# Routed expert rows: added to their tokens' rows in DRAM by scatters of the expert stage, instead of gathered by the routed sum

## The chip, the core and the metric

The kernel runs on one core of a Trainium2 chip. The core has five engines that work side by side and are ordered only by semaphores: TensorE (PE in the profile, its weight loads PEld), VectorE (DVE), ScalarE (ACT), GpSimd (POOL) and SyncE (SP), which here only issues DMAs. Sixteen DMA engines move data between DRAM and the on-chip memory. The metric is the device time of one execution in microseconds (us), lower is better.

## What is computed

A block of two transformer-like layers on x of shape 4 x 1024 x 256, so T = 4096 tokens of D = 256 columns. What matters here is the mixture of experts in its middle:

```python
# x = x + cross-attention(layernorm(x), context)
logits = h @ router_w + router_b                    # h = layernorm(x), 8 experts
topk_p, topk_i = top_k(softmax(logits), 2)
topk_p = topk_p / sum(topk_p)
combine = sum(one_hot(topk_i, 8) * topk_p)          # two weights a token
moe = 0
for e in range(8):
    moe += combine[..., e] * expert_ffn(h, w1[e], b1[e], gate[e], w2[e], b2[e])
shared = expert_ffn(h, sw1, sb1, sgate, sw2, sb2) * sigmoid(shared_weight)
x = x + layernorm(moe + shared) * ln_g + ln_b
# then a long convolution of layernorm(x), and x + layernorm(x) @ sign(W).T
```

Each token's row of `moe` is the weighted sum of the outputs of its two experts.

## The kernel before

The program has five stages one after the other, each a block in which every engine has its own list of instructions; between two blocks all engines meet.

**`attend`** (0 to about 369 us) works on 8 groups of 512 tokens. Its queries take a round trip through DRAM (`qx_d`) in SyncE's queue. It normalises each group's rows into `h2`, stores them to `h2_d`, finds each token's two experts (`top2`), counts rows per expert (`place`) and lets GpSimd scatter each row twice into `xs_d`, where every expert has a region of its own. It also keeps the two weights per token in `wts` and the places in `slots`, and writes tables (`tab`) that say, for each of MT = 39 tiles of TR = 256 rows, which expert it belongs to and where it starts. Experts' weights are loaded to `wf` meanwhile; those of expert 0 are split here.

**`experts`** (369 to 840 us) runs the 39 tiles through a software pipeline: in step i the engines transpose tile i + 1, make the first matrix product and the gelu of tile i, and the second product of tile i - 1. Matmuls are done in float16 pairs (high and low part). TensorE: transposes, 48 matmuls (`e_xh`, `e_xl` by `ws`) in four pairs of column blocks, then 48 more (`e_gh`, `e_gl` by `ws`). ScalarE: `e_xh`, then eight gelus `e_gel`. VectorE: `e_xl`, twice `e_gh` and `e_gl`, then two `e_yo`, which SyncE stores as plain rows to `ys_d`. `expert(engine, i)` reads the tile's expert from `tab` into a register; TensorE does it for the first and again for the second group of matmuls. GpSimd splits the weights of experts 1 to 7 into `ws`, three operations a chunk and eight chunks an expert, then four chunks of the shared expert (`sw`), then clears 86 semaphores. TensorE waits at `w_in` until a tile's expert is split. The helper `paired` writes a few steps out and lets the others run in a hardware loop of two steps a turn. Behind its loop VectorE turns `slots` into places in `ys_d` (`yslots`) and prepares the shared expert's scales.

**`combine`** (840 to 1043 us) takes 16 pairs of 128 tokens through the shared expert, in the same kind of pipeline. Per step GpSimd gathers four times 128 rows (`c_yk` from `ys_d`, by `c_ix`) and computes two small chains (`c_ve`, `c_nb`, `c_rs`, `c_nb`: the inverse deviations of two layer norms) and `c_x`; ScalarE scales the second row (`c_u`); VectorE adds the first (`c_v`), multiplies and adds `c_z` and `c_x` into x, takes statistics, makes `c_gl`, then `c_y`, the sum with the shared expert, and its statistics (`c_st`, `c_mv`). ScalarE normalises it (`c_z`). The Toeplitz blocks for the next stage are loaded by SyncE in its last steps.

**`convolve`** and **`project`** (1043 to 1163 us) don't change.

The lines by which a tile's rows leave the expert stage and come back:

```python
# experts, VectorE, then SyncE
dve.scalar_tensor_tensor(yo[:, 1 - b, t], bank_y[1 - b][t][:, 0:D], 1.0 / WS, bias, ALU.mult, ALU.add)
sp.dma_start(g["ys_d"][bass.ds((i - 1) * TR, TR), :]..., yo[:, 1 - b])
# combine, GpSimd
for t in range(G2):
    for k in range(2):
        pool.indirect_dma_start(out=yk[:, b, k, t], out_offset=None, in_=g["ys_d"][:, :],
                                in_offset=bass.IndirectOffsetOnAxis(ap=ix[:, b, t, k:k + 1], axis=0))
```

## Time and profile before

| | us |
|---|---|
| median of 3 runs | 1165.75 |
| lowest and highest | 1165.01, 1167.41 |
| the profiled execution | 1164.68 |
| its span, first to last instruction | 1162.9 |

| stretch of the span | us | TensorE busy | VectorE | ScalarE | GpSimd |
|---|---|---|---|---|---|
| attention, 0 to 330 | 330 | 296.0 | 167.2 | 144.8 | 128.7 |
| experts, 400 to 800 | 400 | 386.3 | 222.6 | 162.0 | 153.2 |
| combine, 860 to 1010 | 150 | 109.8 | 110.9 | 93.1 | 123.3 |
| convolve, 1043 to 1118 | 75 | 44.9 | 23.2 | 33.7 | 1.5 |

The profile is of one execution. A timeline row gives the start in the span, the length, the engine (with a q: its sequencer or queue), the line, the operation, what it writes and reads, how many instructions the row merges, and in brackets how long the engine had been idle and what ended that. TensorE's clock is one of two, 1.2 or 2.4 GHz; the granted clock is given as a share of the higher one.

### The profile page before, as it was taken

The numbers are of one execution on the slowest core, as the hardware profiler recorded it, in microseconds if no ns is written. First come the engines' busy times: TensorE is split into PE (matmuls) and PEld (weight loads), VectorE is DVE, ScalarE is ACT, GpSimd is POOL, SyncE is SP. The second block draws the span as 40 slices with busy tenths as digits, with TensorE's granted clock in tenths as the row PEclk, the third lists the DMA queues.
The fourth block names the chain that finished last, engine by engine and source line by source line (L and its number), as shares of the span: only waits on it lengthen the run. The fifth ranks groups of instructions, "written<-read, shape, count | busy, mean of one in ns | idle before, by whom it ended". The sixth has DMA issues, their size and how long they took to land. (4 is left out here: it accounts for less than half of the span.)

```text
span 1162.9 us, 28084 instructions
## 1 busy us (share of the span) xinstructions
PE 946.5 (81%) x9160; PEld 712.6 (61%) x9161; DVE 629.9 (54%) x1460; ACT 510.3 (44%) x930; POOL 496.1 (43%) x632
## 2 busy tenths in 40 slices
PE   5899999999861799999999999999677777526555
PEld 3456555565640688888888888888665455325444
DVE  4454665634324566667545444444347777743257
ACT  2453554534310434343434343434256656645435
POOL 4223754423435999999400000000068888730034
PEclk9786999968655899999999999999988788768879
DMA  6654567644225311111111111111142323639923
GB/s 181 185 176 126 178 223 237 207 140 142 74 73 181 129 38 54 36 54 36 54 36 54 36 54 36 54 36 46 37 139 89 101 79 109 221 132 386 423 87 116
DMA packets 100058, 139.50 MB, mean 120 GB/s; under 512 B 9885, under 2 KB 86072, under 8 KB 95770
## 3 DMA queue, kind: packets, MB, share of 16 engines
q1 hardware_dynamic: 91714, 119.92, 30.8%
q0 software_dynamic: 6144, 16.79, 4.4%
q10 hardware_dynamic: 2136, 1.97, 0.5%
q8 instruction: 36, 0.59, 0.2%
q14 instruction: 28, 0.23, 0.1%
HBM read 97.93 MB, written 40.71 MB: 119 GB/s over the span
## 5 line engine op out<-in xcount | busy, mean ns | idle before, releaser
L1334 ACT ACTIVATE e_gel<-bank,e_gbt,e_gst 128x256 f32<-128x256 f32 x312 | 159.0, 560 | 70.0 <-PE bank L1301 70.0
L1313 PE MATMUL bank<-ws,e_gh 128*128 x624 | 170.4, 273 | 15.0 <-issue 9.0
L1299 PE MATMUL bank<-e_xh,ws 128*128 128x256 f16 x624 | 171.5, 275 | 0.3 <-DVE e_xl L1355 0.3
L1300 PE MATMUL bank<-e_xl,ws 128*128 128x256 f16 x624 | 171.1, 274 | 0.0
L1301 PE MATMUL bank<-e_xh,ws 128*128 128x256 f16 x624 | 171.1, 274 | 0.0
L1314 PE MATMUL bank<-ws,e_gh 128*128 x624 | 170.4, 273 | 0.0
L1315 PE MATMUL bank<-ws,e_gl 128*128 x624 | 170.1, 273 | 0.0
L609 ACT ACTIVATE p<-bank 77x512 f32<-77x512 f32 x128 | 75.2, 591 | 149.1 <-PE bank L964 147.4
L559 POOL DMA_INDIRECT xs_d<-h,sc x64 | 63.2, 988 | 139.1 <-DVE sc L779 123.6
L1569 POOL MEMSET c_mhalf<- 128x2 f32 x1 | 0.1, 99 | 273.2 <-POOLq L1221 273.2
L1364 DVE TENSOR_TENSOR e_gl<-e_gel,e_gh 128x1024 f16<-128x1024 f32 x78 | 111.2, 1426 | 2.7
L1362 DVE CAST e_gh<-e_gel 128x1024 f16<-128x1024 f32 x78 | 67.4, 864 | 82.2 <-ACT e_gel L1334 81.9
L1326 ACT ACTIVATE e_xh<-bank 128x512 f16<-128x512 f32 x39 | 23.3, 597 | 201.7 <-PE bank L1286 201.7
L1554 POOL DMA_INDIRECT c_yk<-ys_d,c_ix x64 | 78.5, 1227 | 25.8 <-issue 16.9
L1373 DVE SCALAR_TENSOR_TENSOR e_yo<-bank,e_b 128x256 f32<-128x256 f32 x78 | 29.5, 419 | 102.9 <-PE bank L1315 102.9
L1313 PEld LDWEIGHTS bank<-ws,e_gh 128*128 128x128 f16 x624 | 61.0, 98 | 32.1 <-issue 25.4
L786 DVE TENSOR_REDUCE mx<-bank 128x4 f32<-128x308 f32 x128 | 54.9, 470 | 44.7 <-PE bank L1046 44.1
L1260 POOL TENSOR_TENSOR ws<-e_w,ws 128x512 f16<-128x512 f32 x56 | 74.3, 1326 | 4.7
L1299 PEld LDWEIGHTS bank<-e_xh,ws 128*128 x624 | 61.1, 98 | 18.6 <-issue 7.7
L1777 PE MATMUL bank<-toe,v_hc 128*32 128x128 f16 x1536 | 32.7, 259 | 47.1 <-ACT v_hc L1750 25.5
L1301 PEld LDWEIGHTS bank<-e_xh,ws 128*128 x624 | 61.4, 98 | 7.6
L1314 PEld LDWEIGHTS bank<-ws,e_gh 128*128 128x128 f16 x624 | 61.0, 98 | 7.8
(237 smaller groups left out, 2062.4 us busy)
## 6 DMA issues: line engine op xcount, KB each, us to landing
toe<-toe_d SPq DMA_DIRECT2D x32, 1024.0 KB, 13.6
wf<-in_w SPq DMA_DIRECT2D x16, 1024.0 KB, 10.1
e_xr<-xs_d SPq DMA_DIRECT2D x39, 256.0 KB, 2.7
ys_d<-e_yo SPq DMA_DIRECT2D x39, 256.0 KB, 2.2
q<-qx_d SPq DMA_DIRECT2D x32, 192.0 KB
xa<-in_x SPq DMA_DIRECT2D x8, 512.0 KB, 4.2
qx_d<-qh SPq DMA_DIRECT2D x32, 128.0 KB
x<-in_x SPq DMA_DIRECT2D x8, 512.0 KB, 4.9
```

Source lines behind the costliest of these rows:

```text
L609: act.activation(p32[:, (i * NU + n) % XB], bank_s[n % 2][0:L, :], ACT.Exp, scale=QK_SCALE / PSC).then_inc(p_ex.sem, 1)
L1260: pool.tensor_tensor(out=parts[:, 1], in0=w64[:, :], in1=parts[:, 0], op=ALU.subtract).then_inc(w_lo.sem, 1)
L1299: pe.matmul(out, wh, xh[:, b, k], start=k == 0, stop=False)
L1300: pe.matmul(out, wh, xl[:, b, k], start=False, stop=False)
L1301: m = pe.matmul(out, wl, xh[:, b, k], start=False, stop=k == KD - 1)
L1313: pe.matmul(out, gh[:, 1 - b, f, at], wh, start=f == 0, stop=False)
L1314: pe.matmul(out, gh[:, 1 - b, f, at], wl, start=False, stop=False)
L1315: m = pe.matmul(out, gl[:, 1 - b, f, at], wh, start=False, stop=f == NF - 1)
L1334: act.activation(gel[:, f // 4, f % 4], bank_u[f // 2 % 2][:, (f % 2) * TR:(f % 2 + 1) * TR], ACT.Gelu, bias=gbt[:, b, f:f + 1], scale=gst ...
L1362: dve.tensor_copy(gh[:, b, part], gel[:, c]).then_inc(g_h.sem, 1)
L1364: dve.tensor_tensor(gl[:, b, part], gel[:, c], gh[:, b, part], ALU.subtract).then_inc(g_l.sem, 1)
L1554: pool.indirect_dma_start(out=yk[:, b, k, t], out_offset=None, in_=g["ys_d"][:, :], in_offset=bass.IndirectOffsetOnAxis(ap=ix[:, b, t, k:k ...
```

## The change

The expert stage weighs its own rows and adds them up in DRAM, so that the routed sum finds one finished row per token in `ysum_d`.

- `attend` appends four columns to every scattered row (DX = 260): the token's number, its first expert, its second weight and the difference of the first and the second. Rows that fill up a tile carry the number of a spare row behind the tokens. It stores zeros over all of `ysum_d` (T + 256 rows), in SyncE's queue behind the Toeplitz weights, and computes the shared expert's sigmoid (`sgs`) itself.
- `experts`: `weigh` takes a tile's row numbers (`e_ix`) and the weight of each row (`e_wt`) out of the extra columns; `e_yo` is multiplied by it; `put` on GpSimd adds the 256 rows to `ysum_d` with two indirect DMAs, each pair after the landing of the pair before. The rows, the numbers and the weights lie in rings of RY = 8 tiles. The store to `ys_d` and the index arithmetic behind the loop go. The loops are written out on all engines, and TensorE keeps the register of a tile's expert for its second group of matmuls (`chosen`). The semaphore clears stay at the end of GpSimd's list.
- `combine`: a plain load of `c_yk` by SyncE, between those of `c_xr` and `c_x`, takes the place of the gathers; `c_ix`, `c_u` and `c_v` go, and `c_y` adds `c_yk` directly.

```diff
+DX = D + 4
+RY = 8
...
+                sp.dma_start(g["ysum_d"].rearrange("(k p) n -> p k n", p=P), zt.unsqueeze(1).to_broadcast([P, NT + TR // P, D])).then_inc(kept_st.sem, 16)
...
+                ch(dve.tensor_tensor(w1[:, :], eg[:, :], w0[:, :], ALU.mult))
+                ch(dve.tensor_copy(h2[:, i % 2, :, D], tok[:, i * GT:(i + 1) * GT]))
+                ch(dve.tensor_copy(h2[:, i % 2, :, D + 1], tif[:, :, 0]))
...
+                ch(dve.tensor_copy(h2[:, i % 2, :, D + 2], w1[:, :]))
+                ch(dve.tensor_tensor(h2[:, i % 2, :, D + 3], w0[:, :], w1[:, :], ALU.subtract))
...
-                if exists(i - 1, count):
-                    wait(sp, y_d, y_d.at(i - 1, TR // P), True)
-                    sp.dma_start(g["ys_d"][bass.ds((i - 1) * TR, TR), :].rearrange("(t p) n -> p t n", p=P), yo[:, 1 - b]).then_inc(y_st[1 - b].sem, 16)
...
+            def put(i):
+
+                wait(pool, y_f, y_f.at(i, TR // P))
+                wait(pool, acc, acc.at(i, 0))
+                for t in range(TR // P):
+                    pool.indirect_dma_start(out=g["ysum_d"][:, :], out_offset=bass.IndirectOffsetOnAxis(ap=ix[:, i % RY, t:t + 1], axis=0),
+                                            in_=yo[:, i % RY, t], in_offset=None, compute_op=ALU.add).then_inc(acc.sem, 16)
...
+                put(e - 1)
...
+            for i in range(E - 1, count):
+                put(i)
+                if 0 <= i - count // 2 < NSC:
+                    n = i - count // 2
+                    split((E - 1) * NCK + n, g["swf"][:, n], sw[:, n])
             wait(pool, w_lo, (E - 1) * NCK + NSC)
             for s in done:
                 pool.sem_clear(s)
...
-                    e = expert(pe, i - 1)
+                    e = chosen.pop(i - 1)
...
+            def weigh(i, b, e):
+
+                wait(dve, acc, acc.at(i - RY, 16 * TR // P))
+                dve.tensor_copy(ix[:, i % RY], xr[:, b, :, D]).then_inc(tail.sem, 1)
+                dve.tensor_copy(own[:, :], iota8[:, bass.ds(e, 1)]).then_inc(tail.sem, 1)
+                wait(dve, tail, tail.at(i, 2))
+                dve.tensor_tensor(eq[:, :], xr[:, b, :, D + 1], own[:, :].to_broadcast([P, TR // P]), ALU.is_equal).then_inc(tail.sem, 1)
+                wait(dve, tail, tail.at(i, 3))
+                dve.tensor_tensor(part_w[:, :], eq[:, :], xr[:, b, :, D + 3], ALU.mult).then_inc(tail.sem, 1)
+                wait(dve, tail, tail.at(i, 4))
+                dve.tensor_tensor(wt[:, i % RY], part_w[:, :], xr[:, b, :, D + 2], ALU.add).then_inc(tail.sem, 1)
...
+                    for t in range(TR // P):
+                        wait(dve, y_d, y_d.at(i - 1, t + 1))
+                        dve.tensor_scalar(yo[:, r, t], yo[:, r, t], wt[:, r, t:t + 1], None, ALU.mult).then_inc(y_f.sem, 1)
...
-            paired(dve, count, body)
+            for i in range(-1, count + 1):
+                body(i, i % 2)
...
+            def routed(i, b):
+                wait(sp, y_d, y_d.at(i - 1, 0), True)
+                sp.dma_start(yk[:, b], rows(g["ysum_d"][0:T], i, b)).then_inc(yk_ld[b].sem, 16)
...
-                        dve.scalar_tensor_tensor(ysum[:, 1 - b, t], bank_y[1 - b][t][:, 0:D], sgs[:, 0:1], v[:, t], ALU.mult, ALU.add).then_inc(y_d.sem, 1)
+                        dve.scalar_tensor_tensor(ysum[:, 1 - b, t], bank_y[1 - b][t][:, 0:D], sgs[:, 0:1], yk[:, 1 - b, t], ALU.mult, ALU.add).then_inc(y_d.sem, 1)
```

Three places show how the instructions move. The first is GpSimd's queue in `experts`, where the last chunk of expert 7 is split (`ws`). Before, the shared expert's chunks (`swf`, `sw`) follow at once:

```order
L1256 TENSOR_SCALAR e_w_5267<-wf 128x512 [waits e_w_lo]
L1258 TENSOR_SCALAR ws<-e_w_5267 128x512 [waits e_w_64]
L1260 TENSOR_TENSOR ws<-e_w_5267,ws 128x512 [waits e_w_hi]
L1256 TENSOR_SCALAR e_w_5267<-swf 128x512 [waits e_w_lo,e_w_ld]
L1258 TENSOR_SCALAR sw<-e_w_5267 128x512 [waits e_w_64]
L1260 TENSOR_TENSOR sw<-e_w_5267,sw 128x512 [waits e_w_hi]
```

In the change the same place reads:

```order
L1268 TENSOR_SCALAR e_w_5299<-wf 128x512 [waits e_w_lo]
L1270 TENSOR_SCALAR ws<-e_w_5299 128x512 [waits e_w_64]
L1272 TENSOR_TENSOR ws<-e_w_5299,ws 128x512 [waits e_w_hi]
L1279 DMA ysum_d<-e_yo,e_ix 4352x256 [waits e_w_lo,e_acc,e_y_f]
L1279 DMA ysum_d<-e_yo,e_ix 4352x256
L1279 DMA ysum_d<-e_yo,e_ix 4352x256 [waits e_acc,e_y_f,e_w_ld]
L1279 DMA ysum_d<-e_yo,e_ix 4352x256
L1279 DMA ysum_d<-e_yo,e_ix 4352x256 [waits e_acc,e_y_f]
L1279 DMA ysum_d<-e_yo,e_ix 4352x256
```

The pair of scatters of tile 6 stands behind the last chunk of expert 7, those of tiles 7 and on follow, each waiting for the rows (`e_y_f`) and the landings (`e_acc`); the shared expert's chunks have moved behind tile 19.

The second is VectorE's queue in `experts`, from one tile's `e_xl` on. Before:

```order
L1355 TENSOR_TENSOR e_xl<-bank,e_xh 128x512 [waits e_u_ps]
L91 REGISTER_ALU
L91 REGISTER_ALU [waits e_g_a]
L1362 CAST e_gh<-e_gel 128x1024 [waits e_y_ps]
L91 ISA
L1364 TENSOR_TENSOR e_gl<-e_gel,e_gh 128x1024 [waits e_g_h]
```

In the change:

```order
L1403 TENSOR_TENSOR e_xl<-bank,e_xh 128x512 [waits e_u_ps,e_x_h]
L1375 CAST e_ix<-e_xr 128x2 [waits e_acc]
L1376 ISA
L1376 COPY e_own<-iota_54 128x1
L1378 TENSOR_TENSOR e_eq<-e_xr,e_own 128x2 [waits e_tail]
L1380 TENSOR_TENSOR e_part<-e_eq,e_xr 128x2 [waits e_tail]
L1382 TENSOR_TENSOR e_wt<-e_part,e_xr 128x2 [waits e_tail]
L1411 CAST e_gh<-e_gel 128x1024 [waits e_y_ps,e_g_a]
L1413 TENSOR_TENSOR e_gl<-e_gel,e_gh 128x1024 [waits e_g_h]
```

Between `e_xl` and `e_gh` stand now the five operations of `weigh`, the first of which waits for the landing of older scatters (`e_acc`); the register work of the loop (L91) is gone.

The third is GpSimd's queue in `combine`, one step of the pipeline. Before:

```order
L1542 TENSOR_SCALAR c_ve_9624<-c_mv_9622 128x2 [waits c_z_d,c_mv0]
L1543 TENSOR_SCALAR c_nb_9628<-c_mv_9622 128x2
L1545 TENSOR_TENSOR c_rs_9626<-c_ve_9624,c_mhalf 128x2 [waits c_rs0]
L1547 TENSOR_TENSOR c_nb_9628<-c_nb_9628,c_rs_9626 128x2 [waits c_rs0]
L1542 TENSOR_SCALAR c_ve_9625<-c_mv_9623 128x2 [waits c_h,c_mv1]
L1543 TENSOR_SCALAR c_nb_9629<-c_mv_9623 128x2
L1545 TENSOR_TENSOR c_rs_9627<-c_ve_9625,c_mhalf 128x2 [waits c_rs1]
L1547 TENSOR_TENSOR c_nb_9629<-c_nb_9629,c_rs_9627 128x2 [waits c_rs1]
L1565 TENSOR_TENSOR c_x<-c_x,c_lnb 128x512 [waits c_x_ld1]
L1554 DMA c_yk<-ys_d,c_ix 128x256 [waits c_v_d,c_ix_d]
L1554 DMA c_yk<-ys_d,c_ix 128x256 x3
```

In the change:

```order
L1563 TENSOR_SCALAR c_ve_26005<-c_mv_26003 128x2 [waits c_z_d,c_mv0]
L1564 TENSOR_SCALAR c_nb_26009<-c_mv_26003 128x2
L1566 TENSOR_TENSOR c_rs_26007<-c_ve_26005,c_mhalf 128x2 [waits c_rs0]
L1568 TENSOR_TENSOR c_nb_26009<-c_nb_26009,c_rs_26007 128x2 [waits c_rs0]
L1563 TENSOR_SCALAR c_ve_26006<-c_mv_26004 128x2 [waits c_h,c_mv1]
L1564 TENSOR_SCALAR c_nb_26010<-c_mv_26004 128x2
L1566 TENSOR_TENSOR c_rs_26008<-c_ve_26006,c_mhalf 128x2 [waits c_rs1]
L1568 TENSOR_TENSOR c_nb_26010<-c_nb_26010,c_rs_26008 128x2 [waits c_rs1]
L1578 TENSOR_TENSOR c_x<-c_x,c_lnb 128x512 [waits c_x_ld1]
```

The four gathers and their waits for `c_ix` and `c_v` are gone, the two chains and the addition `c_x` stay as they were.

## Rows read from the trace of the kernel before

**Rows 1.** Busy time of each engine in three stretches, with clock and DMA

```profile
core 0: us, PE busy (x) PEld busy (x) DVE busy (x) ACT busy (x) POOL busy (x), PEclk, DMA share, GB/s
400.00:450.00 50.00, 48.44 (x436) 41.73 (x435) 31.85 (x41) 19.50 (x38) 46.07 (x45) 1.00 0.14 43
600.00:700.00 100.00, 96.25 (x863) 82.32 (x862) 49.67 (x79) 41.48 (x80) 0.00 (x0) 1.00 0.15 47
860.00:1010.00 150.00, 109.80 (x761) 77.90 (x760) 110.87 (x239) 93.09 (x171) 123.27 (x172) 0.83 0.35 109
```

**Rows 2.** Timeline of GpSimd: start, length, operation; chunk and expert starts

```profile
369.37 0.61 POOL L1256 TENSOR_SCALAR e_w<-wf 128x512 f32<-128x512 f32 x1
...
372.01 0.62 POOL L1256 TENSOR_SCALAR e_w<-wf 128x512 f32<-128x512 f32 x1
...
392.95 0.62 POOL L1256 TENSOR_SCALAR e_w<-wf 128x512 f32<-128x512 f32 x1 [0.20 <-POOL ws L1260]
...
473.64 0.62 POOL L1256 TENSOR_SCALAR e_w<-wf 128x512 f32<-128x512 f32 x1 [0.20 <-POOL ws L1260]
```

**Rows 3.** One line's instructions: the gathers of the routed sum

```profile
L1554 POOL DMA_INDIRECT c_yk<-ys_d,c_ix x64: 942/1010/2026, 845.1 to 1007.8; - x64
...
DMA to landing us min/median/max: 2.6/3.4/8.6
```

**Rows 4.** First e_yo by line, and TensorE's timeline at two sets of transposes

```profile
L1373 DVE SCALAR_TENSOR_TENSOR e_yo<-bank,e_b x78: 412/420/426, 401.9 to 835.1; 128x256 f32<-128x256 f32 x78
...
388.41 1.12 PE L1286 MATMUL bank<-ident,e_xr 128*128 128x128 f32 x4 [5.75 <-DMA e_xr<-xs_d]
...
540.42 0.60 PE L1286 MATMUL bank<-ident,e_xr 128*128 128x128 f32 x4
```

**Rows 5.** Timeline of VectorE and ScalarE in the expert stage

```profile
614.14 0.69 DVE L1362 CAST e_gh<-e_gel 128x1024 f16<-128x1024 f32 x1 [1.82 <-ACT e_gel L1334]
614.87 1.23 DVE L1364 TENSOR_TENSOR e_gl<-e_gel,e_gh 128x1024 f16<-128x1024 f32 x1
...
614.46 1.02 ACT L1334 ACTIVATE e_gel<-bank,e_gbt,e_gst 128x256 f32<-128x256 f32 x2 [0.35 <-PE bank L1301]
```

**Rows 6.** Start of the second matmul group; waits of 600 to 700 us

```profile
616.03 0.28 PE L1313 MATMUL bank<-ws,e_gh 128*128 x1 [0.30 <-issue]
...
PEld bank L1313 <- issue: 6.2, 9, 0.8
```

**Rows 7.** Timeline of the routed sum: VectorE, then GpSimd and ScalarE

```profile
859.28 0.87 DVE L1664 SCALAR_TENSOR_TENSOR c_y<-bank,sgs,c_v 128x256 f32<-128x256 f32 x2
...
878.21 1.72 DVE L1652 TENSOR_TENSOR x<-c_z,c_x 128x512 f32<-128x512 f32 x1
...
917.05 0.37 DVE L1625 BATCH_NORM_AGGREGATE c_mv<-c_st 128x2 f32<-128x6 f32 x2
...
922.86 0.69 DVE L1652 TENSOR_TENSOR x<-c_z,c_x 128x512 f32 x1 [0.21 <-DVE c_z L1649]
...
927.40 0.37 DVE L1625 BATCH_NORM_AGGREGATE c_mv<-c_st 128x2 f32<-128x6 f32 x2
...
1016.38 0.87 DVE L1664 SCALAR_TENSOR_TENSOR c_y<-bank,sgs,c_v 128x256 f32<-128x256 f32 x2
...
918.99 0.23 POOL L1542 TENSOR_SCALAR c_ve<-c_mv 128x2 f32<-128x2 f32 x1
...
920.84 1.09 ACT L1602 ACTIVATE c_z<-c_y,c_nb,c_rs 128x256 f32<-128x256 f32 x2 [2.14 <-POOL c_nb L1547]
```

**Rows 8.** End of the expert stage; the semaphore clears by line

```profile
834.80 0.76 DVE L1373 SCALAR_TENSOR_TENSOR e_yo<-bank,e_b 128x256 f32<-128x256 f32 x2 [4.49 <-PE bank L1315]
...
L1276 POOLq EVENT_SEMAPHORE_RANGE_CLEAR  x86: 44/44/48, 566.9 to 573.2; - x86
...
840.00 0.10 POOL L1569 MEMSET c_mhalf<- 128x2 f32 x1 [273.18 <-POOLq L1221]
```

**Rows 9.** Busy time in one stretch of the attention stage

```profile
150.00:160.00 10.00, 9.82 (x118) 5.85 (x122) 6.26 (x14) 5.08 (x9) 7.87 (x11) 1.00 1.04 380
```

More of the change, by code:

```diff
@@ L1163, in experts @@
     gl = mem("e_gl", [P, 2, NF, TR], F16)
-    yo = mem("e_yo", [P, 2, TR // P, D])
+    yo = mem("e_yo", [P, RY, TR // P, D])
+    own = mem("e_own", [P, 1])
+    eq = mem("e_eq", [P, TR // P])
+    part_w = mem("e_part", [P, TR // P])
+    wt = mem("e_wt", [P, RY, TR // P])
+    ix = mem("e_ix", [P, RY, TR // P], I32)
     b1 = mem("e_b1", [P, E, NF])
@@ L1316, in body @@
                     m.then_inc(y_ps.sem, 1)
-            paired(pe, count, body)
+            for i in range(-1, count + 1):
+                body(i, i % 2)
         @block.scalar
```

231 lines of the change are left out of this document (90 added, 141 removed).

## Prediction

> **What bounds the kernel now.** I read the stages first, then inside the two that the change rewrites. The table of stretches [rows 1] shows TensorE busy 96 to 97% of the expert stage (372 to 836 us) and 73% of the routed-sum stage (`combine`, 840 to 1043 us). The first is bound by TensorE; in the second GpSimd is the busiest engine, 123 of 150 us. So an edit of the expert stage pays only if it shortens TensorE's own stream, and costs only if something holds TensorE up; an edit of `combine` pays if it shortens GpSimd's turn.
>
> Within the expert stage GpSimd has a job of its own: it splits each expert's weights into two halves of float16, eight chunks an expert. One chunk takes 2.64 us undisturbed (369.37 to 372.01); experts 2 to 4 took 80.7 us together (392.95 to 473.64), 26.9 each [rows 2]. That work is done far ahead of use, and GpSimd then stands idle from 567 us. The change puts new work into this queue, so its order matters more than its total.
>
> **The adding scatters and the ring of eight.** GpSimd now issues two adding scatters per tile: for tiles 0 to 6 one pair behind each expert's eight chunks, for the others one after another behind expert 7. VectorE writes a tile's rows and indices into one of eight places (`RY`), and `weigh(14)` waits until the scatters of tile 6 have landed. It stands behind `e_xl` and ahead of `e_gh` in VectorE's queue, so `e_gh`, `e_gl` and with them TensorE's second matmul group and ScalarE's next tile queue behind it. The ring covers eight tiles, about 90 us; the seventh pair comes only after all seven splits, some 200 us after the stage begins.
>
> GpSimd's clock, step by step. The nearest price for a scatter is the gather of before: 1.01 us median each on GpSimd, 3.4 us from issue to landing [rows 3]; with 0.3 us between two issues a pair takes 2.3 us. Expert 1's split ends at 392.8, tile 0's rows exist at 401.9 + 0.7 [rows 4], so pair 0 ends at 404.9. Experts 2 to 4 as now, 80.7, and three pairs, 6.9: 492.5. From then on VectorE stands still for much of the time, so a split costs between 21.1 (eight chunks of 2.64) and 26.9; I take 23.2, as VectorE still works about a third of it. Three of those and three pairs: 492.5 + 69.6 + 6.9 = 569.0; tile 6 has landed at 571.4. VectorE's rest of `weigh` takes 0.9, `e_gh` and `e_gl` 1.96 (614.14 to 616.10), two `e_gel` 1.02 [rows 5], so TensorE's third pair of tile 14 starts at 575.3. Now it starts at 540.42 + 0.44 + 24 x 0.11 = 543.5 [rows 4]. Loss 31.8 us. Waits of `weigh(12)` and `weigh(13)` (about 18 and 19 us) lie inside it, not on top. After an idle 5.75 us four transposes took 1.12 us instead of 0.60 [rows 4]: TensorE then ran at 1.2 and not 2.4 GHz. I add 2 us for that: **34**, between 26 (21.1 a split, no clock loss) and 47 (26.9 a split, 2 more for the clock). After tile 14 a pair and its landing need 4.7 us against 11 us a tile, and the queue drains.
>
> **What the written-out loops give back.** `expert` was read from the table twice a tile on TensorE; now once (`chosen`). Between its two matmul groups TensorE idles, 0.30 us at 616.03 by the matmuls, and in 600 to 700 us its weight loads wait 6.2 us for issue in nine such places, 0.69 each [rows 6]. The other read, behind the transposes, is covered. I take 0.5 us a tile. What is saved ahead of tile 14 only lengthens the wait, so 26 tiles count: **-13**, between -6 and -17.
>
> The profile shows no other gain from writing out: the tiles of 400 to 450 us, already straight code, keep TensorE busy 48.4 of 50, the looped ones of 600 to 700 96.3 of 100 [rows 1]. The Trainium skill (Runtime: NRT & Kernel Launch, Instruction fetch mechanics) says that a taken branch to code outside the fetched window waits for a fetch, and that kernels therefore prefer unrolling. By that rule the time would come out lower; it is rival E, and the trace does not agree, as the two rows just named show.
>
> VectorE's additions per tile, five small operations (some 0.9 us with their waits) and two multiplications of 256 columns (0.6 us), fit ahead of `e_gh`, where VectorE waits 1.82 us for ScalarE [rows 5], and behind `e_yo`, which waits for TensorE; nothing there is on the path.
>
> **End of the stage.** Before: from the last `e_yo` at 834.80 to the next stage at 840.00, 5.2 us, filled with the index arithmetic that the change removes [rows 8]. After: `e_yo` and its multiplication 1.4, the last pair 2.3, and only behind it in GpSimd's queue the 86 semaphore clears, which took 6.4 us at 566.9 to 573.2 where nobody waited. Partly beside the issue and landing: 9.5 to 11. **+5**.
>
> **combine.** GpSimd loses four gathers a turn, VectorE `c_ix` and `c_v`, ScalarE `c_u`. A turn takes (1016.38 - 859.28) / 14 = 11.2 us. What is late next is a ring of four engines: VectorE's statistics `c_mv` end (917.42), GpSimd computes `c_nb`, ScalarE `c_z`, VectorE multiplies, adds `x`, takes statistics, makes `c_gl`, `c_y` and the next `c_mv` (ends 927.77). This turn took 10.35, of which 1.57 is GpSimd finishing its gathers (it begins at 918.99) [rows 7]. With GpSimd free some 0.1 remains: 8.9. But then GpSimd's own `c_x` addition falls on VectorE's `x` addition; beside it `x` takes 1.72 and not 0.69 (878.21) [rows 7]. So 8.9 to 9.9; I take 9.7, since the two start within a few tenths of each other in every turn. 14 turns x 1.5 and one shorter last turn: **-22**, between -33 (8.9) and -8 (10.7, if TensorE's idle gaps keep it slow).
>
> The plain loads of `ysum_d` are queued on SyncE between the loads of h2 and of x1; they wait for the row sum of two tiles earlier and are issued almost two turns ahead of their use, against 3.4 us of landing. Free. At the end they stand behind a Toeplitz load, also with two turns of time.
>
> **Attention stage.** A new store zeroes `ysum_d`, 4352 rows of 1 KB, 4.5 MB, from SyncE's queue at about 141 us. At the 380 GB/s of the busiest stretch that is 12 us of all DMA engines, just ahead of a stretch that is already full (share 1.04 at 150 to 160) [rows 9]. The queries' round trip through DRAM stands behind it in SyncE's queue; part of the 12 us falls into its slack, and I take a bit under half. **+5**, between 0 and 12. The token, index and weight columns cost VectorE some four small operations a group, on the path only in the last: +0.5. Scattering rows of 1040 bytes instead of 1024: nothing that I can price.
>
> **Sum** against the profiled execution, 1164.68 us with a span of 1162.9: 34 - 13 + 5 - 22 + 5 + 0.5 = +9.5, so 1174.2. The median of the three runs, 1165.75, is 1.1 above that execution: **1175**.
>
> **Rivals.**
> A. The scatters with addition are dearer than the gathers: if a pair with landing took more than a tile's 11 us instead of 4.7, the ring would stay full to the end, 24 tiles x 1 us and more. For it: each pair waits for the pair before. Against: twice 3.4 us still fits. At 12 us a pair: 1200. Chance 0.08.
> B. `combine` hardly gains, because another ring with ScalarE (2.0 for `c_gel`, 1.1 for `c_gh`, behind `c_gl`) and a TensorE at 1.2 GHz takes GpSimd's place: 10.7 a turn, +14: 1189. The granted clock there is 0.83 now [rows 1]. Chance 0.12.
> C. Faster than before. One mechanism: VectorE, standing still, leaves GpSimd undisturbed, so the splits run at 21.1 each (-6) with no clock loss (-2), and the same absence of collisions holds in `combine`, 8.9 a turn (-11); with the store of zeros hidden (-5) it gives 1151 at its full price. It decides from -12 on, so if `combine` turns stay under 9.2 and the splits near 21. Against: the two `c_x` and `x` additions do meet. Chance 0.19, 0.15 of it faster and 0.04 within 0.2%.
> D. The change doesn't wait as I say: the pairs of tiles 0 to 6 land in time. Then 34 goes and all 39 tiles save 0.5 (-6 more): 1135. But from 369.4 on, seven undisturbed splits (148), seven pairs (16) and the wait for tile 0 (10) take 174 us, to 543.4, and landing and the steps behind it 6 more, with TensorE's third pair due at 543.5. Only a shorter path through the ring than the one I read would do. Chance 0.05.
> E. The loops' branches cost TensorE a fetch each. The 12 turns behind tile 14 would then give back at least one landing each, 2.6 us at the least [rows 3], together 31: 1144. Straight and looped tiles have the same busy share [rows 1], which leaves no room for it. Chance 0.02. (The rule is that of the Trainium skill, Runtime: NRT & Kernel Launch, Instruction fetch mechanics.)
>
> **How the numbers follow.** The forecast case has 0.54, 0.08 of it within 0.2%. A difference under 0.2% (2.3 us) can't be told from no change here. Faster: 0.15 + 0.05 + 0.02 = 0.22; within: 0.04 + 0.08 = 0.12; slower: 0.46 + 0.08 + 0.12 = 0.66. The range of 8 in 10 leaves out D and E, A's far end and the ends of C and B: from 1156, where half of C's mechanism holds, to 1192, where B holds or the splits take 26.9 each.
>
> **What would show it.** In the changed kernel's trace: `e_ix` or `e_own` on VectorE idle some 20 us three times between 500 and 575 us, ended by a DMA on `ysum_d`; TensorE idle there and nowhere else; tiles 11.1 us apart from tile 15 on, with no idle time between the two groups; the clears directly ahead of the next stage; `c_y` 9.7 apart; a shift of block 4 in attention by 5. The prediction is wrong if VectorE never waits for the ring, if scatters land in over 6 us, or if `c_y` keeps 11 us.

## Result: 1192 us, slower, just beyond the upper end

The changed kernel takes 1192.03 us (median of 4 runs, 1188.93 to 1200.30) against 1166.58 before: 1.0218 times as long, 95% interval 1.0172 to 1.0264. I had forecast 1175 with a range of 1156 to 1192. The profiled execution took 1190.39 us, its span is 1187.7 (1162.9 before). Some executions fall into a slower state, with a lower granted clock and over 1.5% above the fastest of their kernel, the profiled ones of e8 and e11 among them; the ratios leave such executions out, the medians don't.

The busy times by stretch, in the order of [rows 1]; the second one is where the wait falls, the last is the routed-sum stage:

```profile
core 0: us, PE busy (x) PEld busy (x) DVE busy (x) ACT busy (x) POOL busy (x), PEclk, DMA share, GB/s
400.00:450.00 50.00, 50.00 (x455) 44.01 (x452) 42.93 (x78) 20.30 (x39) 41.27 (x37) 1.00 0.18 34
500.00:600.00 100.00, 53.28 (x410) 43.80 (x408) 40.54 (x73) 18.26 (x36) 82.88 (x84) 0.76 0.19 29
600.00:700.00 100.00, 100.00 (x907) 87.90 (x905) 64.92 (x144) 42.07 (x81) 53.66 (x35) 1.00 0.41 61
905.00:1050.00 145.00, 103.19 (x800) 75.93 (x798) 106.51 (x217) 88.62 (x155) 65.45 (x131) 0.95 0.35 118
```

TensorE is now busy without a gap at 400 to 450 and 600 to 700 us (48.4 of 50 and 96.3 of 100 before) and loses nearly half of 500 to 600. GpSimd's share of the routed sum fell from 123 of 150 us to 65 of 145.

By milestones of the two traces, after less before. The first `e_yo` starts at 403.0 instead of 401.9 (+1.2). From it to the last tile's `e_yo` 468.9 us pass instead of 432.9 (+36.0). From there to the next stage's first instruction 13.0 instead of 5.2 (+7.8), from that to the first `c_y` +0.5. The fifteen turns from the first to the last `c_y` take 146.0 instead of 165.8 (-19.8), the rest -0.9. The sum is +24.8, the whole difference of the spans. The loss is in the expert stage.

**Who waits there.** One line's instructions in the changed kernel, `e_ix` on VectorE (the first operation of `weigh`), then the scatters; after each its engine's idle time and who ended it, and who waited:

```profile
L1375 DVE CAST e_ix<-e_xr x39: 155/214/731, 378.0 to 847.4; 128x2 int32<-128x2 f32 x39
its engine sat idle before it (us, times) until:
  DMA ysum_d<-e_yo,e_ix: 62.9, 4
...
L1279 POOL DMA_INDIRECT ysum_d<-e_yo,e_ix x78: 1547/1561/2303, 404.6 to 876.4; - x78
its engine sat idle before it (us, times) until:
  DVE e_yo L1428: 135.8, 21
  DMA ysum_d<-e_yo,e_ix: 38.6, 12
...
DMA to landing us min/median/max: 3.6/3.8/5.8
```

The timeline of GpSimd, VectorE and TensorE (start, length, operation, idle time before it) at the first pair, the fourth and the seventh, and the waits that end by them:

```profile
404.64 1.64 POOL L1279 DMA_INDIRECT ysum_d<-e_yo,e_ix  x1 [10.38 <-DVE e_yo L1428]
...
499.10 1.57 POOL L1279 DMA_INDIRECT ysum_d<-e_yo,e_ix  x1 [0.86 <-POOL ws L1272]
...
504.74 0.43 DVE L1375 CAST e_ix<-e_xr 128x2 int32<-128x2 f32 x1 [9.78 <-DMA ysum_d<-e_yo,e_ix]
...
582.52 1.57 POOL L1279 DMA_INDIRECT ysum_d<-e_yo,e_ix  x1 [0.86 <-POOL ws L1272]
584.39 1.57 POOL L1279 DMA_INDIRECT ysum_d<-e_yo,e_ix  x1 [0.30 <-issue]
588.13 0.17 DVE L1375 CAST e_ix<-e_xr 128x2 int32<-128x2 f32 x1 [17.68 <-DMA ysum_d<-e_yo,e_ix]
...
588.91 0.70 DVE L1411 CAST e_gh<-e_gel 128x1024 f16<-128x1024 f32 x1
589.65 1.22 DVE L1413 TENSOR_TENSOR e_gl<-e_gel,e_gh 128x1024 f16<-128x1024 f32 x1
...
592.11 0.39 PE L1325 MATMUL bank<-e_xh,ws 128*128 128x256 f16 x1 [12.39 <-ACT e_gel L1361]
592.30 0.42 PE L1326 MATMUL bank<-e_xl,ws 128*128 128x256 f16 x1
```

The stretch behind it, in the columns of the first table:

```profile
592.00:596.00 4.00, 3.89 (x22) 2.87 (x23) 3.64 (x14) 1.90 (x4) 0.95 (x2) 0.60 0.58 92
```

This is the chain of the prediction: the seventh pair lands, `e_ix` runs, `e_gh` and `e_gl` follow, ScalarE can go on, TensorE's third pair of matmuls starts. But the third pair stands at 592.1, where I had worked out 575.3, and there are four waits instead of three (9.8, 17.8, 17.7, 17.7 us): already the fourth pair, that of tile 3, is late for tile 11. In my ladder it lands at 494.9, and VectorE is there at 494.96 (504.74 less the wait of 9.78): there was no time to spare, so every under-priced step ahead of it became a wait.

### The profile page after: what moved, and what is told of

Same layout as the page of the kernel before. It is cut to its first block and busy times, and to the rows that moved or that the text cites. A ratio compares the mean times of both kernels' runs of the same rounds, so it can differ in the third digit from the quotient of the medians.

```text
span 1187.7 us, 27138 instructions
## 1 busy us (share of the span) xinstructions
PE 936.8 (79%) x9160; PEld 715.7 (60%) x9160; DVE 670.4 (56%) x1686; ACT 494.8 (42%) x896; POOL 541.2 (46%) x646
## 5 line engine op out<-in xcount | busy, mean ns | idle before, releaser
L1325 PE MATMUL bank<-e_xh,ws 128*128 128x256 f16 x624 | 175.2, 281 | 47.1 <-ACT e_gel L1361 46.7
L1279 POOL DMA_INDIRECT ysum_d<-e_yo,e_ix x78 | 124.5, 1596 | 191.4 <-DVE e_yo L1428 135.8
L1326 PE MATMUL bank<-e_xl,ws 128*128 128x256 f16 x624 | 175.0, 281 | 0.0
L1327 PE MATMUL bank<-e_xh,ws 128*128 128x256 f16 x624 | 174.8, 280 | 0.0
L1413 DVE TENSOR_TENSOR e_gl<-e_gel,e_gh 128x1024 f16<-128x1024 f32 x78 | 113.7, 1458 | 2.7
L1325 PEld LDWEIGHTS bank<-e_xh,ws 128*128 x624 | 62.5, 100 | 66.2 <-issue 57.3
L801 DVE TENSOR_REDUCE mx<-bank 128x4 f32<-128x308 f32 x128 | 54.9, 470 | 45.9 <-PE bank L1068 45.4
L1766 PE MATMUL bank<-toe,v_hc 128*32 128x128 f16 x1536 | 33.5, 262 | 45.6 <-ACT v_hc L1739 32.9
L1327 PEld LDWEIGHTS bank<-e_xh,ws 128*128 x624 | 62.7, 101 | 9.0
L1326 PEld LDWEIGHTS bank<-e_xl,ws 128*128 x624 | 62.6, 100 | 7.4
```

Of the source, the lines that this page charges most:

```text
L1279: pool.indirect_dma_start(out=g["ysum_d"][:, :], out_offset=bass.IndirectOffsetOnAxis(ap=ix[:, i % RY, t:t + 1], axis=0), in_=yo[:, i % RY ...
L1325: pe.matmul(out, wh, xh[:, b, k], start=k == 0, stop=False)
L1326: pe.matmul(out, wh, xl[:, b, k], start=False, stop=False)
L1327: m = pe.matmul(out, wl, xh[:, b, k], start=False, stop=k == KD - 1)
L1413: dve.tensor_tensor(gl[:, b, part], gel[:, c], gh[:, b, part], ALU.subtract).then_inc(g_l.sem, 1)
```

## The experiments

"e_yo stretch" below is the time from the start of the first to that of the last `e_yo` instruction in a trace: 433.2 us before (401.9 to 835.1, [rows 4]), 469.3 changed (403.0 to 872.3). Compared by it, executions whose attention stages differ can be set side by side. The kernel before ran beside each group of runs; its medians there were 1167.2 to 1171.4. Each ratio, with its 95% interval, compares an experiment with the executions of its own group; it is not the quotient of the two medians and can differ from it by some tenths of a per cent.

### Is it the ring? Ten places, another order, eleven places

e1, ten places (six small buffers move to free memory to make room):

```diff
-RY = 8
+RY = 10
```

> The changed kernel with ten places for tiles' rows instead of eight, nothing else (six small buffers move to free memory to make room). Ring theory: what stalls the expert stage is that the scatters of tile 6 land at 588 us, behind seven splits, while the weighing of tile 6 + R wants the place. Each place is worth one tile's 11.06 us: two give 22, so 1168 against 1190 for the changed kernel (1192 median), with two stalls of about 28 and 5 us left instead of four; and since VectorE stands still less, the splits run slower, which may take back up to 4. Rival (GpSimd's whole queue is too slow for the stage, so that more places only move the wait): the gaps between tiles come later but sum to 55 us as now, 1190. Rival (TensorE itself stalls for another reason in 500 to 600 us): no change in place or size.

1173.24 us, 1.0034 (0.9994 to 1.0074). Three waits instead of four, 42.8 us instead of 62.9, an e_yo stretch of 450.9, 18.4 less: the 22 that two places are worth, less the 4 that I allowed for slower splits.

e2, same ring, another order in GpSimd's queue:

```diff
-            for e in range(1, E):
+            behind = [12 + (13 * i) // 5 for i in range(count)]
+            early = 0
+            for e in range(1, E):
...
                 for n in range(NCK):
                     split((e - 1) * NCK + n, wf[:, e, n], ws[:, e, n])
...
-                put(e - 1)
+                    if (e - 1) * NCK + n + 1 == behind[early]:
+                        put(early)
+                        early += 1
```

> The changed kernel with GpSimd's queue in another order: the scatters of tile i stand behind chunk 12 + 2.6 i of the 56 chunks of the weight splits instead of behind a whole expert (safe only for a routing like this one's, since a tile may need an expert that is split later). Same work, same ring of eight. Ring theory: every pair is issued within a tile or two of its rows, no weighing waits, the tiles keep 11.06 us throughout: the sum of gaps in 500 to 600 us goes from 55 us over the pace to under 3, and the time falls by 50 to 55: 1136 to 1142. Rival (queue total): GpSimd has 56 chunks of 2.7 to 3.3 us and 39 pairs of 3.45, 290 to 320 us in 470, so it fits; if the scatters themselves are slow beside splits, gaps of a few us stay spread over the tiles: 1150 to 1165.

1140.79 us, 0.9758 (0.9715 to 0.9801). The group of `e_ix` (busy, mean ns | idle before), and two stretches in the columns of the first table:

```profile
L1380 DVE CAST e_ix<-e_xr 128x2 int32<-128x2 f32 x39 | 11.6, 298 | 0.0
```

```profile
500.00:600.00 100.00, 100.00 (x906) 88.03 (x905) 82.94 (x146) 42.38 (x82) 89.69 (x78) 1.00 0.27 46
600.00:700.00 100.00, 100.00 (x907) 88.03 (x905) 72.04 (x149) 42.59 (x83) 62.49 (x48) 1.00 0.33 53
```

No idle time ahead of `e_ix` at all, TensorE busy all of 500 to 600, the stretch 414.4: the ring stall was 54.9 us, and with it gone the same instructions beat the kernel before. GpSimd's total work never was the limit, only its order. Splits now take longer (GpSimd is 90 of 100 us busy), and nobody waits.

The order of e2 is not safe for every routing: `put(i)` waits for tile i's rows, and in the worst case tile i is the only tile of expert i, whose weights must be split ahead of it (every expert has at least one tile). e13 keeps to that rule and takes what memory there is; it also has e1's moved buffers and, as in e4 below, the semaphore clears ahead of the last two pairs:

```diff
-RY = 8
+RY = 11
...
-                put(e - 1)
+                for i in (0,) if e == 1 else (1, 2) if e == 2 else (e,):
+                    put(i)
```

> e8 without its mistake: the changed kernel with eleven places, the scatters of tiles 1 to 6 one split earlier and the clears ahead of the last two pairs; the routed-sum stage and the store of zeros are as in the changed kernel. Ring theory: from the first to the last e_yo 438 us as in e8 (469 in the changed kernel, 414 without any stall), so 31 less, and the routed-sum stage takes its 146 us again: 1192 - 31 - 1 = 1160, against 1163 to 1178 for the kernel before and 1173 for ten places. Rival (the time that e8 and e11 lost ahead of the first e_yo, 419 and 435 us, comes with the eleven places and not with the execution): 1175 or more.

1164.11 us, 0.9984 (0.994 to 1.0027): a tie with the kernel before. The stretch is 438.8, two waits are left:

```profile
L1377 DVE CAST e_ix<-e_xr 128x2 int32<-128x2 f32 x39 | 11.2, 286 | 30.3 <-DMA ysum_d<-e_yo,e_ix 30.3
```

The rival fell too: the first `e_yo` is at 408.1, so the late ones of e8 and e11 (419 and 435) don't come with the eleven places.

### What a scatter with addition costs

e3 takes the addition out, so each token's row keeps only one of its two contributions:

```diff
-                                            in_=yo[:, i % RY, t], in_offset=None, compute_op=ALU.add).then_inc(acc.sem, 16)
+                                            in_=yo[:, i % RY, t], in_offset=None).then_inc(acc.sem, 16)
```

> The changed kernel with the scatters writing their rows plainly instead of adding them; so each token's row holds only one of its two contributions. It prices the addition: a pair takes 3.45 us of GpSimd (1.56 each), the plain scatters of the attention stage take 0.99 each. Theory that the addition is dear: 0.95 to 1.05 each, a pair 2.3; the seventh pair ends 7 x 1.15 = 8 us earlier, the end of the stage 1.2 earlier: 1181. Rival (the price is that of the row or of the descriptors in this queue, not of the addition): 1.56 each as now, no change, 1190. Landing 3.8 us now; if the addition is slow in memory, 2.4 to 3.4.

1187.75 us, 1.0163 (1.0117 to 1.021); the same line as above in this kernel:

```profile
L1279 POOL DMA_INDIRECT ysum_d<-e_yo,e_ix x78: 954/960/1814, 403.2 to 864.0; - x78
...
DMA to landing us min/median/max: 2.3/2.4/4.5
```

The addition costs 0.60 us of GpSimd and 1.4 us until landing for each scatter of 128 rows of 1 KB. The stretch is 9.4 us shorter than with it (459.9), 8 of it expected on the seventh pair. The time followed only in part: the median is 4.3 us under the changed kernel's where 9 to 11 were expected (runs from 1179.09 to 1193.75), and the end of the stage took 14.5 us from the last tile's `e_yo`, not 13.0, although 1.2 less was expected (see the last section). My price, that of a gather (1.01 and 3.4, [rows 3]), was 0.55 too low on the engine. The kernel before had a scatter too, `xs_d`, at 0.99 us and without addition.

### What the written-out loops give

e2 with the number read again:

```diff
-                    e = chosen[i] = expert(pe, i)
+                    e = expert(pe, i)
...
-                    e = chosen.pop(i - 1)
+                    e = expert(pe, i - 1)
```

> The interleaved kernel of e2 (no ring stall, so every tile counts) with the expert's number read from the table a second time on TensorE's side, ahead of each tile's second matmul group, as the kernel before does; the loops stay written out. Theory (the read between the two matmul groups costs about 0.5 us a tile, and all that the written-out loops give is its removal): from the first to the last e_yo 414 + 38 x 0.5 = 433 us, the kernel before's own 432.9, so 1160 instead of 1141. Rival (it is the loops' own branches and not the read that cost the kernel before 0.5 us a tile): 414 as in e2, 1141. The attention stage ahead of it varies by up to 10 us between executions, so the stretch between the two e_yo decides, not the total alone.

1158.32 us, 0.9937 (0.9898 to 0.9976). The stretch is 433.5, 19.1 more than in e2 and the kernel before's own 433.2. TensorE's weight loads wait ahead of the second group again; a row of the waits in 620 to 720 us, and under it the one that both kernels have (in the changed kernel the first is missing):

```profile
PEld bank L1344 <- issue: 5.5, 9, 0.7
PEld bank L1330 <- issue: 2.0, 8, 0.2
```

So 0.50 us a tile, all of it the one read; the branches of the loops gave nothing that shows (433.5 against 433.2), against rival E.

### The end of the stage

e4 puts the semaphore clears ahead of the last two pairs:

```diff
             for i in range(E - 1, count):
+                if i == count - 2:
+                    for s in done:
+                        pool.sem_clear(s)
                 put(i)
...
-            for s in done:
-                pool.sem_clear(s)
```

> The changed kernel with the 86 semaphore clears ahead of the last two pairs in GpSimd's queue instead of behind them. Theory A (the clears, 5.9 us, stand on the path to the next stage): the stage's start moves from 884.9 to about 879, -6: 1184. Theory B (GpSimd's drain at the end of the stage, 3.97 us long now, waits for the last scatter in any case, so the clears ran beside it): the drain gets longer instead, and 0 to 2 us are gained: 1188 to 1190.

1194.59 us, 1.0217 (1.0172 to 1.0263): no gain in the median, and the trace bears out theory B. GpSimd's timeline at the end of the changed kernel's expert stage, and below it two of its lines:

```profile
874.58 1.55 POOL L1279 DMA_INDIRECT ysum_d<-e_yo,e_ix  x1 [2.92 <-DMA ysum_d<-e_yo,e_ix]
876.43 1.55 POOL L1279 DMA_INDIRECT ysum_d<-e_yo,e_ix  x1 [0.30 <-issue]
884.95 0.10 POOL L1580 MEMSET c_mhalf<- 128x2 f32 x1 [6.96 <-POOLq L1235]
```

```profile
L1300 POOLq EVENT_SEMAPHORE_RANGE_CLEAR  x87: 37/38/47, 874.8 to 880.7; - x87
...
L1235 POOLq DRAIN  x1: 3969/3969/3969, 880.7 to 880.7; - x1
```

and that of e4:

```profile
885.78 1.55 POOL L1279 DMA_INDIRECT ysum_d<-e_yo,e_ix  x1 [0.30 <-issue]
892.98 0.10 POOL L1581 MEMSET c_mhalf<- 128x2 f32 x1 [5.64 <-POOLq L1235]
```

From the last scatter to the next stage 8.5 us changed, 7.2 without the clears: they cost 1.3, not their 5.9, since the drain behind them grows from 3.97 to 8.4 when they are gone. What the end really costs is that drain, and that the last pair waits 2.9 us for the landing of the pair ahead. The kernel before had 0.04 us of drain there, long after its last DMA from GpSimd.

### The routed sum

A turn takes 10.1 to 10.2 us between two starts of `c_y` in the middle of the stage and 9.7 on average (146.0 / 15). Two of these rows show what is left of the ring, GpSimd's `c_x` beside VectorE's `x`; the first is `c_z`, undisturbed:

```profile
938.03 0.69 DVE L1639 TENSOR_TENSOR c_z<-c_z,c_lng 128x512 f32<-128x512 f32 x1 [2.21 <-ACT c_z L1606]
...
938.74 1.26 POOL L1578 TENSOR_TENSOR c_x<-c_x,c_lnb 128x512 f32<-128x512 f32 x1
...
938.94 1.62 DVE L1642 TENSOR_TENSOR x<-c_z,c_x 128x512 f32 x1 [0.21 <-DVE c_z L1639]
```

e6 moves the `c_x` addition from the end of GpSimd's turn to its head:

```diff
             def body(i, b):
+                if exists(i - 1, count):
+                    wait(pool, x_ld[1 - b], x_ld[1 - b].at((i - 1) // 2, 16), True)
+                    pool.tensor_tensor(out=xin[:, 1 - b], in0=xin[:, 1 - b], in1=lnb.unsqueeze(1).to_broadcast([P, G2, D]), op=ALU.add).then_inc(xb_d.sem, 1)
                 if exists(i - 2, count):
                     rstd(0, i - 2)
                 if exists(i - 3, count):
                     rstd(1, i - 3)
```

> The changed kernel with one line moved in the routed-sum stage: GpSimd adds the bias to c_x at the head of its turn and not behind both statistics. Theory (the ring of four engines holds 9.8 us a turn now, of which 0.9 is that this addition and VectorE's addition into x slow each other, x taking 1.61 instead of 0.69): 8.9 a turn, 12 turns x 0.9 = 11 us less, 1181 for 1192. Rival (it then meets VectorE's statistics or c_gl instead and costs the same there): 9.8 a turn, no change. Rival (ScalarE's c_gel and c_gh behind c_gl bind the turn anyway): 9.5 or so, -3.

1236.90 us, 1.063 (1.0559 to 1.0702). Far off all three expectations: 12.0 to 13.5 us a turn. The groups of GpSimd and VectorE in 940 to 1060 us (busy, mean | idle before, releaser):

```profile
L1574 POOL TENSOR_TENSOR c_x<-c_x,c_lnb 128x512 f32<-128x512 f32 x10 | 12.6, 1263 | 79.6 <-DMA c_x<-x_d 79.6
...
L1642 DVE TENSOR_TENSOR x<-c_z,c_x 128x512 f32 (+1 forms) x9 | 6.2, 692 | 1.8 <-DVE c_z L1639 1.7
```

The collision is gone (0.69), but the load of `c_x` is issued behind `c_yk`'s, which waits for `c_y`, and lands 3 us later; GpSimd waited 8 us a turn for it with the statistics queued behind. At the end of its turn this wait was slack, ahead of the statistics it is part of the ring.

e9 puts the same three lines between the two statistics:

```diff
                 if exists(i - 2, count):
                     rstd(0, i - 2)
+                if exists(i - 1, count):
...
                 if exists(i - 3, count):
                     rstd(1, i - 3)
```

> The changed kernel with GpSimd's addition into c_x between its two statistics instead of behind them (e6 had it ahead of both, where it waited 8.8 us a turn for its load, which lands about 4 us after c_y). Theory (that load lands at about the end of the first statistics, 998.3 against 998.0 in the changed kernel's turn at 994 to 1004, so nothing waits, and x takes 0.69 and not 1.61 us since the two additions no longer meet): 9.2 to 9.3 a turn instead of 10.1 to 10.2 between two starts of c_y, 11 us less in all, 1181. Rival (the second statistics come 1.3 us later, ScalarE's c_h and h3h with them, and these are followed by c_gel in its queue): 10.0 or more, no gain. Rival (the load is a little late in every turn and the ring slows down as in e6): 12 or more.

1192.44 us, 1.022 (1.016 to 1.0279): no change. Now `x` takes 0.69 but `c_z` takes 0.91 to 1.58 instead of 0.69 in the turns from 949 to 999 us. In 920 to 1020 us ScalarE no longer waits for `c_gl` (`c_gel` 0.0 us of idle time, 15.2 in the changed kernel's 930 to 1020); it waits 33.5 us ahead of `c_h` for the second statistics, where it had waited 7.6. That is the first rival, with a new collision on top; how much each of the two costs was not separated.

```profile
949.09 1.31 DVE L1639 TENSOR_TENSOR c_z<-c_z,c_lng 128x512 f32<-128x512 f32 x1 [2.14 <-ACT c_z L1606]
950.62 0.69 DVE L1642 TENSOR_TENSOR x<-c_z,c_x 128x512 f32 x1 [0.22 <-DVE c_z L1639]
```

```profile
L1597 ACT ACTIVATE c_gel<-bank,sgbt,sgst 128x256 f32<-128x256 f32 x40 | 19.2, 567 | 0.0
...
L1611 ACT ACTIVATE c_h<-x,c_nb,c_rs 128x256 f32 (+1 forms) x20 | 10.9, 592 | 33.5 <-POOL c_nb L1568 33.5
```

### The store of zeros

e7 issues it twice, into a second array:

```diff
+                sp.dma_start(g["zdup_d"].rearrange("(k p) n -> p k n", p=P), zt.unsqueeze(1).to_broadcast([P, NT + TR // P, D])).then_inc(kept_st.sem, 16)
```

> The changed kernel with the 4.5 MB store of zeros issued a second time, into another DRAM array, directly behind the first. My prediction's price for one was 5 us of the attention stage (0 to 12). Theory (it pushes the queries' round trip back by its 10 to 12 us, of which a bit under half reaches the end): the first e_yo comes 5 to 8 us later, 1197 to 1200. Rival (its delay is used up in slack two blocks later, as the blocks' starts of the changed kernel suggest: 5.6 us late at the fifth, level again at the seventh): 0 to 2 us, 1190 to 1194, the first e_yo within what executions of one kernel differ by (401.6 to 411.9 so far).

1219.10 us, 1.0452 (1.0374 to 1.053): the second one costs 27 us, five times my price for the first. SyncE's timeline, first of the kernel before (the two query loads), then of the changed kernel, then of e7:

```profile
141.24 1.27 SPq L443 DMA_DIRECT2D q<-qx_d  x2
```

```profile
140.47 0.49 SPq L437 DMA_DIRECT2D ysum_d<-zt  x1
141.01 11.87 SPq L451 DMA_DIRECT2D q<-qx_d  x2
```

```profile
140.73 0.49 SPq L438 DMA_DIRECT2D ysum_d<-zt  x1
141.26 10.51 SPq L439 DMA_DIRECT2D zdup_d<-zt  x1
151.81 17.44 SPq L453 DMA_DIRECT2D q<-qx_d  x2
```

The same two loads take 1.27 us to issue before, 11.87 behind one 4.5 MB store and 17.44 behind two. One such stop of 10 us was mostly taken up by slack in the changed kernel's profiled execution (its first `e_yo` is 1.2 us late); two are not (434.7, so 31.7 later).

e10 moves the store to the start of the expert stage:

```diff
+            sp.wait_ge(z_m.sem, 1)
+            sp.dma_start(g["ysum_d"].rearrange("(k p) n -> p k n", p=P), yo[:, RY - 1, 0].unsqueeze(1).to_broadcast([P, NT + TR // P, D])).then_inc(z_st.sem, 16)
             for i in range(-1, count + 1):
                 body(i, i % 2)
```

> The changed kernel with the store of zeros out of the attention stage: it is issued at the start of the expert stage from SyncE, behind that stage's first loads, and the first scatter waits for it. e7 showed that a second store there costs 25 to 30 us of the attention stage, far more than my 5. Theory (the first one costs what my prediction said or more, and executions differ in how much, 401.6 to 411.9 us for the first e_yo): the first e_yo comes 4 to 8 us earlier than the middle of those six, 398 to 402, and the time falls from 1192 to 1184 to 1188. Rival (the first one is hidden in slack, and only the second overflows it): first e_yo as spread as now, 1189 to 1195. Rival (it now delays the expert stage's own loads): first e_yo later by up to 12 us.

1201.67 us, 1.0275 (1.0193 to 1.0356), the last rival. The next tile's load stood behind it and took 11.45 us to issue, such a load 0.43 otherwise:

```profile
378.49 0.53 SPq L1261 DMA_DIRECT2D ysum_d<-e_yo  x1
380.00 11.45 SPq L1244 DMA_DIRECT2D e_xr<-xs_d  x1
```

From the first `e_ix` to the first `e_yo` 36.8 us pass (374.5 to 411.3), 25.0 in the changed kernel (378.0 to 403.0).

e14 cuts it in four, on the kernel of e2:

```diff
+                if 1 <= i < 5:
+                    if i == 1:
+                        sp.wait_ge(tw_lo.sem, 1)
+                    lo, hi = (NT + TR // P) * (i - 1) // 4, (NT + TR // P) * i // 4
+                    sp.dma_start(g["ysum_d"].rearrange("(k p) n -> p k n", p=P)[:, lo:hi], zt.unsqueeze(1).to_broadcast([P, hi - lo, D])).then_inc(kept_st.sem, 16)
```

> The interleaved kernel of e2 with the store of zeros cut in four pieces of 1.1 MB, one in each of four blocks of the attention stage, instead of one piece in the third. In the changed kernel the queries' second load is issued 10.5 us after the first there (141.0 and 151.5), 0.6 us in the kernel before, because SyncE cannot issue behind the long store. Theory (one store costs a part of these 10 us, as my 5): the first e_yo at 401 to 406 and not 410, 1133 to 1137. Rival (its delay is slack, what executions differ in has other causes): the first e_yo within 401 to 412, 1139 to 1143. Rival (four pieces meet four busy places): later than 412.

1137.07 us, 0.9746 (0.9681 to 0.9811), the median 3.7 less than that of e2. Behind the second piece come five small stores, in 4.1 us, and then the query loads, issued in 1.34 us; behind the other three pieces these loads take 2.04 to 2.06:

```profile
139.82 0.43 SPq L511 DMA_DIRECT2D ysum_d<-zt  x1
...
144.42 1.34 SPq L450 DMA_DIRECT2D q<-qx_d  x2
```

The stop of 10 us is gone for certain. That the first `e_yo` moved from 410.0 to 400.8 by it is less so: in the profiled executions with the one store in one piece it lay anywhere from 401.6 to 411.9 (419.3 in e8's), whatever else they changed. The 3.7 us between the medians come from two groups of runs, in which the kernel before differs by 2.4 too; the ratios, 0.9758 and 0.9746, have overlapping intervals. A gain in time over e2 is not shown.

### Versions put together

> A version for any routing: eleven places (all that fit), the scatters of tiles 1 to 6 one expert's split earlier than in the changed kernel (tile i behind the split of expert i), the semaphore clears ahead of the last two pairs, and e6's c_x addition first. Ring theory: three places give 33 us, less some 5 because VectorE's work slows the splits again, the earlier order some 6 (now the pair of tile 7, which follows the last split, binds instead of tile 6's), so 15 to 22 us of stall are left of 55; clears 1; c_x 11 if e6's theory holds. 1190 - 37 - 1 - 11 = 1141, or 1152 without the last. The kernel before on this chip: 1163 to 1178.

1207.46 us, 1.0341 (1.0253 to 1.0428), far over both expectations: e13 with e6's mistake in it. The stretch was 438, as in e13, the turns of the routed sum 12 to 13.5.

> The version for any routing again: eleven places, scatters of tiles 1 to 6 one split earlier, clears ahead of the last two pairs (all as in e8), now with e9's place for c_x and e10's place for the store of zeros. From the changed kernel's 1190: expert stage 438 instead of 469 between first and last e_yo as e8 showed (-31, with 26 us of stall left), clears -1, c_x -11 if e9's theory holds, zeros 0 to -5: 1142 to 1147, under the kernel before. If c_x gives nothing: 1153 to 1158.

1169.47 us, 0.9999 (0.9972 to 1.0026): e8 with e9's place for `c_x` and e10's store. It misses both expectations, and its ratio can't be told from e13's, so neither change gave anything that shows here. What e10's store costs shows again: 36.8 us from the first `e_ix` to the first `e_yo`.

> The interleaved queue of e2 (no ring stall) with e9's c_x, e10's zeros and the early clears. From e2's 1141: -11, 0 to -5, -1: 1124 to 1129; if c_x gives nothing 1135 to 1140. The kernel before on this chip 1157 to 1178.

1144.01 us, 0.9782 (0.9736 to 0.9828), over what was expected and against 0.9758 of e2, with overlapping intervals: `c_x` gives nothing here either. The first `e_ix` comes 6.6 us earlier than in e2 (376.5 and 383.1), and the store at the head of the expert stage takes that back, with 36.8 instead of 26.9 us to the first `e_yo`.

> e13 and e14 together, the version for any routing: 1160 if the pieces give nothing, 1153 to 1156 if they give what the theory of e14 says; a stretch of 438 us between first and last e_yo in either case.

1161.40 us, 0.9945 (0.9901 to 0.999): e13 with e14's pieces, nearest to what was expected if the pieces give nothing; the stretch is 438.8 again. Of the versions safe for any routing it is the only one whose interval lies below 1, by half a per cent and barely; its own difference from e13 is within both intervals. For this routing e14 and e2 are the fastest, by 2.5 and 2.4%.

## Why the prediction was wrong

The sign, the mechanism and the place were right. The time lies 17 us over the forecast, at the end of the range, and nearly all of it in one term: the stall less the register read came to 36.0 us where I had 21. The misses of the other terms, +2.8, +2.2 and -4.3, nearly cancel, which is luck. By the order of the sum:

- **Ring stall, 34 predicted (26 to 47): this is the step that failed, by its size.** The third pair of tile 14 starts at 592.1, with 575.3 worked out and 543.5 before. The attention stage's 1.2 taken off, that is 47.4 us, and TensorE then ran mostly at 1.2 GHz after its idle 12.4 us (0.60 granted in 592 to 596 us, and its first matmuls 0.21 us apart, not 0.11), which cost some 1.6 of these 4 us; so 49. It went beyond the upper end because more than one input was too low. The seventh pair starts 15.8 us later than in my ladder: 1.2 by the attention stage; 0.8 because the first pair waits for the multiplications behind `e_yo`, which the ladder had left out; 7.1 because each of six pairs takes GpSimd 3.45 us and not 2.3 (e3: the addition); 3.2 for the splits of experts 2 to 4 (83.9, not 80.7), 3.5 for the last three (24.4 each, not 23.2). The rest, 1.0, lies behind the seventh pair's start: it lands 5.6 us later and not 4.7. So the addition, with 7.1 and most of this 1.0, is the largest single part, and the splits, with 6.7, are nearly as large. I had varied the splits and the clock for the range, and held the scatter's price at the row of a gather, as if a bound, though an adding scatter is another operation than a gather (1.56 us against 0.96 without the addition, e3). In e2's terms the whole stall is 54.9 us, since it also swallows what the tiles ahead had saved.
- Three waits between 500 and 575 us predicted, four between 495 and 588 measured, for the same reason: the fourth pair had no slack.
- **Register read, -13 (0.5 a tile):** right; e5 gives 0.50. From the third pair of tile 14 to the last tile's `e_yo` 279.8 us pass instead of 291.3: 11.5 less, 13.1 without the slow clock at its head.
- **End of the stage, +5 (9.5 to 11 us in all):** 13.0 in all, +7.8. The last pair starts 2.6 us behind `e_yo` and not 1.4, since it waits for the landing of the pair ahead; it takes 3.4 us and not 2.3; and 7.0 us pass behind it. These are GpSimd's drain, with the clears that I counted hidden beside it (e4: they cost 1.3), so the sum was nearer than its reasoning.
- **Routed sum, -22 (9.7 a turn):** -19.8; 9.7 on average, with the collision of `c_x` and `x` that I named as the reason for it not being 8.9.
- **Store of zeros, +5, and columns, +0.5:** +1.2 in the profiled execution, from one trace on each side. The delay is there (10 us in SyncE's queue) and was used up before the stage ended. e7 shows that it is no fixed price.

Rivals: A named the scatters' addition as dear and was ruled out at 12 us a pair; the truth lies between, 3.45 on the engine and 3.8 to landing, which the six-fold ladder multiplied. B did not come in, and against its reason TensorE's granted clock in the routed sum rose, from 0.83 to 0.95. C's condition, splits of 21.1 while VectorE stands still, failed: they took 24.4. Most chunks of the last three experts keep 2.64 us, but VectorE's burst after each release meets some (the one from 508.25 to 512.91 takes 4.66). D would have needed a shorter path; its result is what e2 reaches by another order. E fell with e5. The rule behind E (the Trainium skill, Runtime: NRT & Kernel Launch, Instruction fetch mechanics: a taken branch outside the fetched window costs a fetch) leaves no mark in this kernel's loops, whose removal alone gives nothing that can be seen; whether their branches leave that window no run here shows.

Not settled: how much of the 10 us by which attention stages differ between executions comes from the store of zeros. The first `e_ix` starts at 374.8 to 385.0 us in nine profiled executions with the one store in attention, and at 374.0 to 376.5 in the four with it cut in pieces or moved away (e10, e12, e14, e15), 4.6 less in the mean (e8 and e11 left out). That is about my +5, but it is few executions, and the kernel before, which has no such store, varies by 16 us in time as well. What GpSimd's drain waits for stays open too.

## What to carry to other kernels

A ring between two engines is paid for by the longest span in the consumer's queue, not by its mean: write down the time at which place k comes free and the time at which it is wanted, for each k, and look for another order before buying places (here an order was worth 55 us, two places 18). In such a ladder every unit price is multiplied, so an operation that the trace does not show needs its own upper bound, above that of its nearest relative. And before moving an operation within an in-order queue, look up the landing time of what it waits for (e6: 8 us of waiting a turn, for one addition moved ahead of the statistics).
